# The query's share of the key bias: from sixteen two-column matmuls to a row product on VectorE

### What does this kernel compute?

```python
x = x + jnp.tanh(g_xattn[0]) * _L0_xattn_ref(_layernorm(x), ctx_1024, ...)
x = x + jnp.tanh(g_ffn[0]) * _L0_ffn_ref(_layernorm(x), ...)
x = x + jnp.tanh(g_xattn[1]) * _L1_xattn_ref(_layernorm(x), ctx_1024, ...)
x = x + jnp.tanh(g_ffn[1]) * _L1_ffn_ref(_layernorm(x), ...)

# in both attentions
Q = x @ Wq.T + bq
K = ctx @ Wk.T + bk
scores = jnp.einsum('bqh,bkh->bqk', Q, K) * scale
softmax(scores, axis=-1) @ V
```

### What does the change do?

`tensor_bias` goes. Once per layer TensorE spreads the pull vector over all partitions as a row of 256 (two matmuls of a broadcast column with the identity), and ScalarE copies it to `pull_row`. Per batch VectorE multiplies each of the four tiles of token rows by that row and sums along it, with the biases' dot product as the start, straight into `rcol`; the products overwrite the rows, so this waits until TensorE has turned them. In layer 0 the product moves to a place right behind the turned columns' low parts. ScalarE's next normalization, and the exponentials whose buffer shares memory with the rows, wait for it.

```diff
-            pull = fold_cols[:, KD:2 * KD]
-            q.e.tensor_copy(key_pull[:, :, 0], pull).then_inc(*los.mark(("pull_hi", layer)))
-            q.wait_ge(*los.last())
-            q.e.tensor_tensor(key_pull[:, :, 1], pull, f32(key_pull[:, :, 0]), ALU.subtract).then_inc(*los.mark(("pull", layer)))
...
+        def tensor_pull_row(q, layer):
+
+            use = ("pull_row", layer)
+            bank, emptied = gen.take(use, his, use)
+            q.wait_ge(*emptied)
+            q.wait_ge(*los.of("fold_cols", layer))
+            for k in range(KD):
+                mm = q.e.matmul(bank[:, k * P:(k + 1) * P], fold_cols[:, KD + k:KD + k + 1].to_broadcast([P, P]), ident,
+                                start=k == 0, stop=k == KD - 1, skip_group_check=True)
+            mm.then_inc(*folded.mark(use))
+
+        def scalar_pull_row(q, layer):
+            use = ("pull_row", layer)
+            q.wait_ge(*folded.of(*use))
+            act_high(q, use, att[layer].pull_row[:, :], gen.of(use)[:, 0:D])
...
-        def tensor_bias(q, layer, b):
-            x, use = att[layer].xl[b % 2], ("bias", layer, b)
-            bank, emptied = gen.take(use, soft, use)
-            q.wait_ge(*emptied)
-            q.wait_ge(*los.of("pull", layer))
-            q.wait_ge(*los.of("xl", layer, b, KD - 1))
+        def vector_bias(q, layer, b):
+
+            rows, bias_dot = normed_rows("in", layer), fold_cols[:, 2 * KD + layer:2 * KD + layer + 1]
+            q.wait_ge(*turned_x.of("xl", layer, b, KD - 1))
+            q.wait_ge(*his.of("pull_row", layer))
+            q.wait_ge(*soft.last())
             for i in range(TT):
-                for k in range(KD):
-                    for part in x:
-                        mm = q.e.matmul(bank[:, 2 * i:2 * i + 2], part[:, k, i * P:(i + 1) * P], key_pull[:, k, :],
-                                        start=i == 0 and k == 0 and part is x[0], stop=k == KD - 1, skip_group_check=True)
-            mm.then_inc(*bias_row.mark(use))
-
-        def vector_bias(q, layer, b):
-            use = ("bias", layer, b)
-            parts = gen.of(use)[:, 0:2 * TT].rearrange("p (i h) -> p i h", h=2)
-            bias_dot = fold_cols[:, 2 * KD + layer:2 * KD + layer + 1]
-            q.wait_ge(*bias_row.of(*use))
-            q.wait_ge(*soft.last())
-            q.e.tensor_copy(rcol[:, b % 2, :], parts[:, :, 0]).then_inc(*soft.mark())
-            q.wait_ge(*soft.last())
-            q.e.scalar_tensor_tensor(rcol[:, b % 2, :], parts[:, :, 1], bias_dot, rcol[:, b % 2, :], ALU.add, ALU.add).then_inc(
-                *soft.mark(use))
+                q.e.tensor_tensor_reduce(rows[:, i, :], rows[:, i, :], att[layer].pull_row[:, :], 1.0, bias_dot, ALU.mult, ALU.add,
+                                         rcol[:, b % 2, i:i + 1]).then_inc(*soft.mark(("bias", layer, b)))
...
                 if more:
                     vector_turn_x(q, "xl", 0, b + 1)
+                    vector_bias(q, 0, b + 1)
...
                 vector_diff(q, b)
-                if more:
-                    vector_bias(q, 0, b + 1)
-                else:
+                if not more:
                     convert(q, "d", [quarter(0, 0, 3)])
                 vector_gate(q, b)
```

More of the change, by code:

```diff
@@ L131 @@
     matmul = transpose = activation = tensor_copy = tensor_tensor = tensor_scalar = scalar_tensor_tensor = op
-    tensor_reduce = reciprocal = bn_stats = bn_aggr = memset = nop = then_inc = wait_ge = dma_start = op
+    tensor_reduce = tensor_tensor_reduce = reciprocal = bn_stats = bn_aggr = memset = nop = then_inc = wait_ge = dma_start = op
     indirect_dma_start = reg_mov = reg_add = op
@@ L198, in build @@
         adding, added, other_there = signal("adding"), signal("added"), signal("other_there")
-        folded, turned_x, projected, bias_row = signal("folded"), signal("turned_x"), signal("projected"), signal("bias_row")
+        folded, turned_x, projected = signal("folded"), signal("turned_x"), signal("projected")
         scored, turned_probs, mixed_up, turned_mix = (signal(n) for n in ("scored", "turned_probs", "mixed_up", "turned_mix"))
@@ L271, in build @@
         rinv2 = sb("rinv2", [P, 2, TT, 2])
-        key_pull = sb("key_pull", [P, KD, 2], F32R)[:, :, :]
         fold_cols = sb("fold_cols", [P, 2 * KD + 2])
@@ L331, in attention_memory @@
                 m.x.append(sb(n + "x3", [P, TT, D], F32, st))
+                sb(n + "hold", [P, 200], F32, st)
+            m.pull_row = sb(n + "pull_row", [P, D], F32, st)
             return m
@@ L673, in scalar_apply @@
                 q.wait_ge(*turned_x.of("xl", layer, b - 1, KD - 1))
+                q.wait_ge(*soft.of("bias", layer, b - 1))
                 if layer == 0:
@@ L935, in scalar_softmax @@
                 q.wait_ge(*(combined.of("work", b - 1) if i else back_mixed.of(b - 1, TT - 1)))
+                if i:
+                    q.wait_ge(*soft.of("bias", 0, b))
             q.e.activation(p[:, 0:full].rearrange("p (c w) -> p c w", w=CW), ps[:, 0:CHUNKS - 1, 0:CW], ACT.Exp,
@@ L1155, in scalar_back_scores @@
                     q.wait_ge(*turned_x.of("xl", 0, min(b + 1, BATCH - 1), KD - 1))
+                    q.wait_ge(*soft.of("bias", 0, min(b + 1, BATCH - 1)))
                 dst = other_probs(i)
@@ L1722, in tensor_attention_0 @@
             tensor_queries(q, 0, 0)
-            tensor_bias(q, 0, 0)
+            tensor_pull_row(q, 0)
             for b in range(BATCH):
@@ L1782, in tensor_attention_0 @@
                 tensor_gate(q, b)
-                if more:
-                    tensor_bias(q, 0, b + 1)
             tensor_turn_block(q, 0, 0, 0)
@@ L1798, in scalar_attention_0 @@
             scalar_queries(q, 0, 0)
+            scalar_pull_row(q, 0)
             convert(q, "a", first[5:8])
@@ L2030, in tensor_attention_1 @@
             tensor_queries(q, 1, 0)
-            tensor_bias(q, 1, 0)
+            tensor_pull_row(q, 1)
             for t in range(LAST + 2):
@@ L2063, in tensor_attention_1 @@
                 elif i == 3:
-                    if more:
-                        tensor_bias(q, 1, b + 1)
                     if b >= 2:
@@ L2077, in scalar_attention_1 @@
             scalar_queries(q, 1, 0)
+            scalar_pull_row(q, 1)
             for t in range(LAST + 2):
```

### What did one profiled run look like?

The page is one execution under the profiler, slowest core; times in us unless marked ns, Lnnn a source line. Parts: engine busy times, 40 slices in busy tenths (PEclk is TensorE's granted clock), DMA queues, the critical chain, the costliest instruction groups (busy, mean ns, idle before and its releaser), DMA issues. The chain is left out here.

```text
span 1437.5 us, 25731 instructions
## 1 busy us (share of the span) xinstructions
PE 1368.0 (95%) x9996; PEld 1260.1 (88%) x9996; DVE 768.2 (53%) x1667; ACT 737.5 (51%) x1403; POOL 484.3 (34%) x378
## 2 busy tenths in 40 slices
PE   6999999999998999999999999899999988999997
PEld 5976966967865999999999999799999978999996
DVE  5555666666566453552553423466676774456422
ACT  4354444453444555555555545345544454666554
POOL 0100100000001664655665544202111136667553
PEclk9999999999998999999999999999999999999998
DMA  6111022031023553553553333312123155565332
GB/s 235 41 38 63 16 91 62 16 93 61 18 78 98 136 149 48 149 149 53 146 148 60 57 55 62 98 45 79 57 83 107 31 186 155 130 164 138 61 55 39
DMA packets 73680, 127.57 MB, mean 89 GB/s; under 512 B 7952, under 2 KB 53664, under 8 KB 73504
## 3 DMA queue, kind: packets, MB, share of 16 engines
q1 hardware_dynamic: 46816, 81.92, 17.3%
q0 software_dynamic: 26688, 43.34, 15.8%
HBM read 100.44 MB, written 24.79 MB: 87 GB/s over the span
## 5 line engine op out<-in xcount | busy, mean ns | idle before, releaser
L2526 DVE TENSOR_TENSOR m_hidden_lo<-m_act_out,m_hidden_hi 128x512 fp32r<-128x512 f32 x224 | 154.8, 692 | 352.1 <-ACT m_hidden_hi L2466 341.5
L428 PE MATMUL banks<-m_down_hi,m_hidden_hi 128*128 128x256 f32 x896 | 258.5, 289 | 1.2 <-DVE m_hidden_lo L2526 0.8
L428 PE MATMUL banks<-m_down_lo,m_hidden_hi 128*128 128x256 f32 x896 | 256.1, 286 | 2.2 <-issue 2.2
L428 PE MATMUL banks<-m_down_hi,m_hidden_lo 128*128 128x256 f32 x896 | 255.9, 286 | 0.0
L428 PE MATMUL banks<-m_xt_hi,m_up_hi 128*128 128x256 f32 x640 | 184.2, 288 | 1.4 <-DVE m_xt_lo L2509 1.4
L428 PE MATMUL banks<-m_xt_hi,m_up_lo 128*128 128x256 f32 x640 | 180.9, 283 | 0.0
L428 PE MATMUL banks<-m_xt_lo,m_up_hi 128*128 128x256 f32 x640 | 180.8, 282 | 0.0
L428 PEld LDWEIGHTS banks<-m_down_hi,m_hidden_hi 128*128 128x128 f32 x896 | 172.3, 192 | 4.3 <-DVE m_hidden_lo L2526 1.0
L428 PEld LDWEIGHTS banks<-m_down_lo,m_hidden_hi 128*128 128x128 f32 x896 | 172.2, 192 | 2.6 <-issue 2.6
L428 PEld LDWEIGHTS banks<-m_down_hi,m_hidden_lo 128*128 128x128 f32 x896 | 172.0, 192 | 0.0
L2466 ACT ACTIVATE m_hidden_hi<-m_act_out 128x512 fp32r<-128x512 f32 x224 | 141.6, 632 | 7.1
(11 more groups left out here) (396 smaller groups left out, 3511.0 us busy)
## 6 DMA issues: line engine op xcount, KB each, us to landing
stage<-in_up SPq DMA_DIRECT2D x22, 512.0 KB, 5.1
stage<-in_down SPq DMA_DIRECT2D x21, 512.0 KB, 4.1
stage<-in_ctx_rows SPq DMA_DIRECT2D x20, 512.0 KB, 3.8
stage<-in_ctx_cols SPq DMA_DIRECT2D x24, 402.0 KB, 3.8
m_stage<-in_down SPq DMA_DIRECT2D x10, 512.0 KB, 4.9
m_stage<-in_up SPq DMA_DIRECT2D x9, 512.0 KB, 5.2
rows<-xn SPq DMA_DIRECT2D x8, 528.0 KB, 3.5
stage<-in_ctx_picked SPq DMA_DIRECT2D x8, 512.0 KB, 4.4
```

Source lines behind the costliest of these rows:

```text
L428: mm = q.e.matmul(dst, a, b, start=first and n == 0, stop=last and n == 2, skip_group_check=True)
L2526: q.e.tensor_tensor(lo, m.act[(n * HP + h) % ACTS], f32(hi), ALU.subtract).then_inc(*hidden_lo.mark((layer, n, h)))
```

### How long did it take before?

| what | value |
|---|---|
| time, median of three runs | 1445.96 us (1443.44 to 1447.94) |
| span of the profiled execution | 1437.5 us |
| TensorE matmul busy (PE) | 1368.0 us, 95% |
| VectorE busy (DVE) | 768.2 us, 53% |
| ScalarE busy (ACT) | 737.5 us, 51% |
| GpSimd busy (POOL) | 484.3 us, 34% |
| two-column matmuls of `tensor_bias` | 128 (64 on high, 64 on low parts), median 250 ns each |

### What was expected?

TensorE, busy 95% of the span, was taken to bound the kernel where the change acts. 1445.96 - 11.7 (3 x 2.10 + 3 x 1.79) + 1.2 given back = 1435.5 us, range 1430.5 to 1442.0.

### Faster or slower?

The kernel needs nearly the same time, 0.46% less.

The kernel after takes 1443.17 us (median of 20 runs, 1434.66 to 1450.38), the kernel before 1448.72 us in the 20 runs beside it (1441.85 to 1457.95). The ratio is 0.9954, 95% interval 0.9934 to 0.9973: faster by 6.7 us, interval 3.9 to 9.6 us. The two medians differ by 5.55 us, which lies inside that interval. The forecast was a gain of 10.5 us and 1435.5 us with a range up to 1442.0; the time lies 1.2 us above that range, and the forecast gain had the right sign and was too large.

What follows compares the result with a forecast made beforehand.

Steps and rivals of the forecast that it cites:

- Cost read from the distance of starts: In TensorE's queue, two-column matmuls listed with 250 ns start 0.11 us apart, so a batch costs far less than their summed durations.
- Layer 0 at 2.10 us a batch: Layer 0, TensorE: removing the sixteen matmuls saves 2.10 us, from the first of them to the next scores, in three batches.
- Layer 1 at 1.79 us a batch: Layer 1, TensorE: removing the sixteen matmuls saves 1.79 us, from the first of them to the next work, in three batches.
- 1.2 us given back to VectorE's products: Mainly layer 1, where VectorE is busier: the added products make some low halves later, giving back about 1.2 us in all.
- Nothing from the first batch of a layer: First batch of each layer: no gain, as scores need the queries' low half from VectorE and the matmuls only fill that wait.
- The gate's output sooner, and its turning without a wait: Batch's end: VectorE no longer waits for TensorE (6.02 us idle) before the gate; turning the output, reached 2 us sooner, need not wait.
- Slower products, the way to the other side: VectorE: a product with sum costs some 1 us, giving back all 11.7 us, leaving about 1446 us; chance within 0.3%: 0.17.
- That the saved time passes through the experts to the end: Behind the attention: everything shifts with the saved time, since the experts are TensorE-bound too; no separate size given.

### Why was the prediction right in its direction and wrong in its size?

**The main cause.** The kernel became faster by 6.7 us (interval 3.9 to 9.6) because sixteen two-column matmuls per batch left the queue of TensorE, whose matmuls are listed as busy for 95% of the span. That is worth 1.79 us in each of three batches of layer 0 (5.41 us from the gate's last matmuls to the second score before, 3.62 us after; 5.4 us together) and 2.1 us in all of layer 1, 7.5 us by the traces. With the change in layer 0 alone the kernel was 4.5 us faster (interval 1.6 to 7.4), and its layer 1 ran as before: the three distances from a fourth tile's maximum to the next batch's first maximum add up to 39.71 us there, 39.70 us before the change and 37.61 us after it.

**Cost read from the distance of starts: right.** The forecast priced a two-column matmul by the 0.11 us between two starts and not by its listed 250 ns. Sixteen take 1.79 us, not 4 us. Their weight loads, 128 columns each, start 0.11 us apart too and are listed with 0.19 us, as are those of the 402-column score matmuls. The Trainium skill, "TensorE: Matmul & The Clock Gate", section "LDWEIGHTS (loading the stationary operand)", puts a load at its columns divided by 1.2, in nanoseconds, an estimate of 107 ns for 128; the measured 0.11 us agrees.

**Layer 0 at 2.10 us a batch: a term of the wrong size.** The forecast took the distance from the first two-column matmul to the first score, 2.10 us. Of that 0.3 us belongs to the first matmul behind the gate, whatever it is: the score matmul that now stands there takes 0.59 us to its successor instead of 0.27. 3 x 0.3 = 0.9 us of 6.3 could not be had.

**Layer 1 at 1.79 us a batch: the step that failed.** The forecast held that TensorE's time there is saved whole, as no idle time stood around the matmuls, and counted 5.4 us; 2.1 us came of it. The matmuls stood behind the fourth tile's scores and ahead of the next batch's first scores. Between those two runs a chain on other engines: VectorE's maximum starts at 1012.11, ScalarE's exponential at 1014.42, its conversion of the next columns at 1016.24, VectorE's low halves at 1017.14 and they end at 1019.04; at 1019.19 TensorE starts the next scores, after 0.90 us of waiting.

The chain starts with the fourth tile's scores, ahead of the removed matmuls, so their removal did not move it: it took 6.94 us before (1011.89 to 1018.83) and 6.93 us after. In the kernel before, TensorE started the next scores 0.84 us behind its end, at 1019.67. Some 0.15 us of that pass after the change too (1019.04 to 1019.19), so about 0.7 us of the 1.79 us could be saved there; after the change TensorE reaches the next scores earlier and waits 0.90, 0.90 and 0.40 us.

Measured against the work just ahead, the next scores start 1.14, 1.13 and 0.63 us later than in the kernel before, 2.9 us together. That would leave 2.5 us of the 5.4; the distances between batches show 2.1 us. Most of the difference lies in the first of the three batches, where after the change VectorE itself comes to the next maximum without idle time (it had waited 0.29 us for TensorE there before). With the first two high halves converted in ScalarE's idle time ahead of the exponential, which shortens that chain, the three waits were gone and layer 1 gave 4.5 us.

The timeline of the kernel after at that place, VectorE and ScalarE, from the fourth tile's maximum on:

```profile
1012.11 1.83 DVE L916 TENSOR_REDUCE top<-banks 128x1 f32<-128x1608 f32 x1 [2.55 <-PE banks L429]
...
1014.42 1.27 ACT L938 ACTIVATE a_probs<-banks,nbias 128x1206 f32<-128x1206 f32 x1 [1.71 <-DVE nbias L922]
...
1016.24 1.63 ACT L531 ACTIVATE a_ctx_cols_hi<-stage 128x804 fp32r<-128x804 f32 x2
...
1017.14 1.90 DVE L539 TENSOR_TENSOR a_ctx_cols_lo<-stage,a_ctx_cols_hi 128x804 fp32r<-128x804 f32 x2 [0.80 <-ACT a_ctx_cols_hi L531]
```

The same place in the kernel before, VectorE and TensorE:

```profile
1011.89 1.83 DVE L916 TENSOR_REDUCE top<-banks 128x1 f32<-128x1608 f32 x1 [2.53 <-PE banks L428]
...
1016.93 1.90 DVE L538 TENSOR_TENSOR a_ctx_cols_lo<-stage,a_ctx_cols_hi 128x804 fp32r<-128x804 f32 x2 [2.10 <-ACT a_ctx_cols_hi L530]
...
1019.67 0.43 PE L428 MATMUL banks<-a_ctx_cols_hi,a_cols_hi 128*128 128x402 f32 x1
```

The brackets of the low halves' lines (L539 after, L538 before) are the reading that decides: VectorE, with the products done, sat idle 0.80 us for ScalarE's conversion, and in the kernel before 2.10 us.

**1.2 us given back to VectorE's products: not so.** The forecast expected some of the gain to be lost because the products make low halves late. With the products left out altogether, layer 1's three distances between batches added up to 37.80 us (37.61 with them), and TensorE's waits were no shorter (2.4 us in all against 2.2). That kernel's ratio, 0.9944 (0.9917 to 0.9971), is not to be told from the change's 0.9954. The estimate of their length, 1.7 to 2.0 us per batch, was right (1.7 us), and so was it that they fit into layer 0's 2.05 us of slack, of which 0.44 us are left. The sum on top of the product is cheap: the products start 0.41 us apart, where a product without a sum is listed with 0.42 us, and the read of the accumulator is an instruction of its own of 0.08 us. The Trainium skill, "VectorE: DVE Perf Modes", section "Two Vector instructions with no wait between them", says that an operation that also writes out its accumulator is two instructions; the trace agrees.

**Nothing from the first batch of a layer: right.** The forecast expected no gain there, because the first scores need the queries' low halves anyway. In the kernel after, TensorE waits 1.12 us for them before the first scores of either layer, where the matmuls used to stand, and layer 0's first scores come 2.19 us after the start of the queries' last matmul (2.27 us before).

**The gate's output sooner, and its turning without a wait: right.** VectorE's product for the gate starts 1.3 us sooner behind the gate's matmuls (4.35 instead of 5.65 us), and TensorE, which reaches the turning of the output sooner, does not wait for it.

**Slower products, the way to the other side: did not happen.** The strongest rival was that a product with its sum takes some 1 us, so that four of them hold up maxima and low halves and give the whole gain back. They take 0.41 us each. Moving them showed that late products can cost that much: with layer 1's products behind the columns' low halves, TensorE met a second wait of up to 1.34 us in each batch, and layer 1's distances added up to 42.60 us, 2.9 us more than before the change.

**The sum.** Forecast 6.3 + 5.4 - 1.2 = 10.5 us, by the traces 5.4 + 2.1 = 7.5 us, measured 6.7 us with 3.9 to 9.6. The 1.2 us taken off brought the forecast nearer to the measured gain by luck, as nothing was lost where it was taken off. The predicted time also started from three runs of the kernel before with a median of 1445.96 us; 20 runs gave 1448.72 us, so 2.8 of the 7.7 us between forecast and time lie in that start, and 4.9 us in the gain (10.5 us forecast, 5.6 us between the medians). That the saved time passes through the experts to the end, as the forecast held, is not shown by the traces: in the six of them, one execution each, layer 1's experts took between 272.0 and 285.4 us.

### What carries over to other kernels?

When work is taken out of a busy engine, look up for each place the next instruction that depends on another engine, and follow its chain back to where it starts. If the chain starts ahead of the removed work, the gain there ends when that instruction's wait begins, even if the engine showed no idle time before the change. The slack is read from the other engines' timeline: when the operand was done, against when the busy engine used it. Here that slack was 0.84 us at the place looked at, and 1.79 us were taken out.

Before work is moved from one engine to another, look whether its result is needed. Here the term is added to the row's maximum and taken off again ahead of the exponential, and the kernel with neither the matmuls nor the products that make it had a ratio of 0.9944 to the kernel before.

### What was not expected of the hardware?

The first matmul behind the gate's takes 0.3 us longer to its successor (0.42 against 0.11 us, 0.59 against 0.27 us), a cost that stays with the place when the instruction there is taken away. Why was not tried. After a wait, too, TensorE does not lose just the wait: behind the three waits of 0.90, 0.90 and 0.40 us in layer 1, the distance from the work ahead of the wait to the score matmul is 1.14, 1.13 and 0.63 us longer than in the kernel before, which had no wait there. The 0.23 us more are an overlap that is lost. The kernel before, and the kernel after at the second of the waits:

```profile
1018.32 1.59 PE L959 MATMUL banks<-small,a_probs 128*65 128x128 f32 x13
1019.67 0.43 PE L428 MATMUL banks<-a_ctx_cols_hi,a_cols_hi 128*128 128x402 f32 x1
```

```profile
1016.71 1.58 PE L961 MATMUL banks<-small,a_probs 128*65 128x128 f32 x13
1019.19 0.43 PE L429 MATMUL banks<-a_ctx_cols_hi,a_cols_hi 128*128 128x402 f32 x1 [0.90 <-DVE a_ctx_cols_lo L539]
```

Without a wait the score matmul starts 0.24 us ahead of the listed end of the work before it (1018.32 + 1.59 = 1019.91). A wait is counted from that end (1016.71 + 1.58 = 1018.29), so its cost is the wait and this overlap.
